# A residual block's last elementwise stage: work moved from VectorE and GpSimd to products with diagonals on TensorE

## The chip, the cores and the metric

The kernel runs on the eight cores of one Trainium2 chip, every core with the same program and without any exchange between them. Each core computes 32 of the 256 output channels of the second convolution, and all of the first layer, which the second one needs. The metric is the device time of one execution in microseconds, set by the slowest core. A core's engines are TensorE (PE in the rows), VectorE (DVE), ScalarE (ACT), GpSimd (POOL) and SyncE (SP), which issues most DMAs; each runs its own list of instructions in order and waits on semaphores.

## The reference

Two layers of the same form, on x of 32 images, 256 channels, 28x28 pixels, in fp32:

```
a   = alpha * (sign((x - beta) / alpha) + beta)           # binary activation
w_b = sign(w - mean(w)) * deviation(w) + mean(w)          # binary weights, per output channel
y   = batchnorm(conv3x3(a, w_b), gamma, beta_bn)          # mean and variance over images and pixels
z   = y + x
out = pos * relu(z) - neg * relu(-z)                      # maxout with two slopes per channel
```

The second layer takes the first one's `out` as its x. The change concerns the last two lines of the second layer alone. With the normalization's slope `scale2` and offset `bias2` per channel, the sum is s = scale2 * conv + x1, and the output is

```
out = (pos - neg) * relu(s + bias2) + neg * (s + bias2)
    = bend2 * relu(s + bias2) + (lin2 * s + linbias2)
```

with `bend2` = pos - neg, `lin2` = neg and `linbias2` = neg * bias2. The relu part is called the bend here, and the part in the second brackets the line.

## The kernel before

The first layer's convolution is done for 32 images one after the other, its batch statistics are then turned into coefficients, and the second layer follows image by image with the first layer's finish. The second layer's results lie on 128 partitions as 4 images x 32 own channels: a *group* (g = 0 to 7) is four images, 128 partitions x 784 pixels of fp32. Of each group, `z2(g)` holds the raw convolution, `x1(g)` the first layer's output, `spare(g, 0)` and `spare(g, 1)` are two free areas of that size; all lie in the tile `conv`. PSUM is two tiles: `prod`, three pairs of banks, and `term`, one pair. `TILE` is half a group, 392 pixels, one bank.

The order of every engine is written out by hand, and semaphores join them. The part that matters begins when TensorE finishes the last group's convolution (`spread2`, L611 and L613):

- VectorE takes the last statistics from PSUM (`statistics2`, L1112) and goes through a serial chain of small operations (`norm_coefficients2`, L1118 to L1131). In its midst a product of TensorE (L676, with the matrix `comb`) adds the four images of each channel, and ScalarE takes a square root (L707). The chain ends in `scale2`, `bias2` and `linbias2`; the semaphore `final_ready` tells of them. Then VectorE makes `diagonal`, a 128x128 fp32 matrix with `scale2` on its diagonal (L1219).
- ScalarE meanwhile copies the last group's convolution out of PSUM (L852).
- Groups 0 to 4 (`ON_VECTOR`): VectorE makes the sum s (L1225), ScalarE the bend (L865), ScalarE (groups 0, 2) or GpSimd (groups 1, 3, 4: `LINE_BY_POOL`, L1365) the line.
- Groups 5 to 7 (`ON_PE`): TensorE makes the sum in PSUM from `diagonal` x `z2` and identity x `x1` (L683, L684), ScalarE the bend and the line from there (L865, L867).
- VectorE puts all eight outputs together in place of `x1`, bend2 * bend + line (L1231), and SyncE stores each as it is ready, 392 KB (L408).

A product over a half group in fp32, 128x128 by 128x392, is one instruction of the program and two MATMUL records in the trace.

Of the kernel before, what the change touches and what calls it, by code (L numbers as in the profile page):

```python
# [17 lines left out]
PIX = SIDE * SIDE  # L18
# [30 lines left out]
ON_PE = [5, 6, 7]  # L49

ON_VECTOR = [g for g in range(QUADS) if g not in ON_PE]

LINE_BY_POOL = [1, 3, 4]

AHEAD = 2
# [24 lines left out]
def binary_resnet_block(nc, x, w1, w2, params, ident16, rows16, const32, out):  # L80
# [5 lines left out]
    with ctx:  # L86
# [3 lines left out]
        def sem(name):  # L90
            return ctx.enter_context(nc.semaphore(name))
# [144 lines left out]
        def final_banks(g):  # L236

            return prod[:, {5: 2, 6: 0, 7: 1}[g], :, :]
# [84 lines left out]
        relu_ready = sem("relu_ready")  # L323
# [12 lines left out]
        on_pe_done = sem("on_pe_done")  # L336
# [16 lines left out]
        def _(sp):  # L353
# [52 lines left out]
            for g in range(QUADS):  # L406
                sp.wait_ge(out_ready, g + 1)
                sp.dma_start(out[g], x1(g)).then_inc(out_stored, 16)  # L408
            sp.wait_ge(out_stored, 16 * QUADS)

        @block.tensor
        def _(pe):
# [273 lines left out]

        @block.scalar
        def _(act):
# [168 lines left out]
            for g in range(QUADS):  # L857
                if g in ON_VECTOR:
                    act.wait_ge(normal_ready, ON_VECTOR.index(g) + 1)
                    bend_in, bend_to, line_to = z2(g), spare(g, 1), spare(g, 0)  # L860
                else:
                    act.wait_ge(on_pe_done, ON_PE.index(g) + 1)
                    bend_in = final_banks(g)[:, :, 0:TILE]
                    bend_to, line_to = (spare(g, k).rearrange("p (r c) -> p r c", r=2) for k in (1, 0))
                last = nc.scalar.activation(bend_to, bend_in, ACT.Relu, bias=bias2)  # L865
                if g not in LINE_BY_POOL:
                    last = nc.scalar.activation(line_to, bend_in, ACT.Identity, bias=linbias2, scale=lin2)  # L867
                last.then_inc(relu_ready, 1)

        @block.vector  # L870
        def _(dve):
# [244 lines left out]
            def norm_coefficients2():  # L1116
# [5 lines left out]
                link(copy(tot2, prod[:, 0, 0, 0:2]))  # L1122
# [97 lines left out]
            for k in range(QUADS + AHEAD):  # L1220
                if k < len(ON_VECTOR):
                    g = ON_VECTOR[k]
                    dve.wait_ge(z2_copied, g + 1)
                    dve.wait_ge(x1_ready, g + 1)
                    stt(z2(g), z2(g), scale2, x1(g), ALU.mult, ALU.add).then_inc(normal_ready, 1)  # L1225
                if k >= AHEAD:
                    g = k - AHEAD
                    dve.wait_ge(relu_ready, g + 1)
                    if g in LINE_BY_POOL:
                        dve.wait_ge(line_ready, LINE_BY_POOL.index(g) + 1)  # L1230
                    stt(x1(g), spare(g, 1), bend2, spare(g, 0), ALU.mult, ALU.add).then_inc(out_ready, 1)  # L1231
# [214 lines left out]
```

## Time and profile before

| | us |
|---|---|
| three timed executions | 440.58, 441.34, 441.29; median 441.29 |
| the profiled execution | 442.38 |
| its span on the slowest core (core 6), first to last instruction | 440.6 |
| spans of the eight cores | 437.5 to 440.6 |
| busy in the span of core 6 | VectorE 394.5, TensorE 366.9, ScalarE 354.5, GpSimd 146.6 |

The span is what the rows below are measured in: their times are microseconds from core 6's first instruction. The last elementwise stage is the stretch from about 417 us to the end, a twentieth of the span, and how busy an engine is over the whole span says little of it. In that stretch the rows are read one by one: which engine's work ends last, and what that work waited for.

### The profile page before, as it was taken

How to read it: one execution, taken by the hardware profiler on the slowest of the kernel's cores; microseconds unless marked ns; L12 is line 12 of the kernel's file. 1: busy time of each engine (PE TensorE's matmuls, PEld its weight loads, DVE VectorE, ACT ScalarE, POOL GpSimd, SP SyncE). 2: the span in 40 equal slices, each digit the busy share in tenths (PEclk: the TensorE clock that was granted, in tenths of full speed). 3: DMA queues.
4: the chain of work that ended last, by engine and by line, in shares of the span. 5: the costliest groups of instructions: out<-in, count | busy, mean ns of one | idle time of the engine just before them, and what ended most of it. 6: DMA issues, size and time to landing. Idle time of an engine off the chain costs nothing. (4 is left out here: it accounts for less than half of the span.)

```text
span 440.6 us, 8391 instructions; the slowest of 8 cores (437.5 to 440.6 us)
## 1 busy us (share of the span) xinstructions
PE 366.9 (83%) x3233; PEld 188.4 (43%) x3233; DVE 394.5 (90%) x617; ACT 354.5 (80%) x477; POOL 146.6 (33%) x172
## 2 busy tenths in 40 slices
PE   0089799999999997999999713879999889888963
PEld 0045345545555553555555301234444444344431
DVE  6679698999999998799999988589999999999686
ACT  1898879789889899898977874889899899899055
POOL 7001734430040400403005003346575565565022
PEclk9999989999999999899999965579999999999968
DMA  7968332423423424242060022767768768750006
GB/s 198 341 206 284 108 113 75 146 78 143 146 84 138 145 75 147 74 146 75 1 219 1 1 31 71 216 209 237 225 185 252 209 166 254 211 170 23 1 36 255
DMA packets 19293, 62.75 MB, mean 142 GB/s; under 512 B 3206, under 2 KB 4022, under 8 KB 19126
## 3 DMA queue, kind: packets, MB, share of 16 engines
q1 hardware_dynamic: 18678, 61.92, 44.7%
q8 instruction: 25, 0.41, 0.4%
q10 hardware_dynamic: 576, 0.30, 0.3%
q14 instruction: 14, 0.11, 0.1%
HBM read 55.79 MB, written 3.21 MB: 134 GB/s over the span
## 5 line engine op out<-in xcount | busy, mean ns | idle before, releaser
L553 PE MATMUL prod<-q,w1t 128*128 128x392 f16 (+3 forms) x1152 | 201.4, 332 | 3.6 <-DVE conv L970 2.3
L553 PEld LDWEIGHTS prod<-q,w1t 128*128 128x128 f16 x1152 | 110.2, 99 | 87.9 <-issue 16.3
L1340 POOL TENSOR_TENSOR late<-late,xs 128x784 f32<-128x784 f32 x32 | 61.3, 1915 | 77.8 <-DVE late L1061 77.8
L774 ACT ACTIVATE q<-late,small 128x784 f16<-128x784 f32 x64 | 66.3, 1035 | 15.6 <-DVE q L1074 7.6
L1061 DVE SCALAR_TENSOR_TENSOR late<-conv,small,prod 128x784 f32<-128x784 int16 x64 | 64.9, 1019 | 8.2 <-PE prod L505 8.1
L985 DVE SCALAR_TENSOR_TENSOR late<-term,small,conv 128x784 f32<-128x784 f32 x60 | 61.6, 1027 | 7.4 <-PE term L505 7.4
L970 DVE SCALAR_TENSOR_TENSOR late<-late,prod 128x784 int16<-128x784 int16 x64 | 61.7, 964 | 7.1 <-ACT late L727 6.5
L776 ACT ACTIVATE w1t<-late,small 128x784 f16<-128x784 f32 x64 | 65.7, 1027 | 0.0
L732 ACT ACTIVATE late<-late 128x784 f32<-128x784 f32 x64 | 54.6, 853 | 11.5 <-DVE late L985 10.2
L978 DVE TENSOR_TENSOR conv<-conv,late 128x1568 int16<-128x1568 int16 x64 | 62.4, 976 | 0.1
L1268 POOL TENSOR_TENSOR vert<-sums 128x420 f16<-128x420 f16 x8 | 7.2, 906 | 164.7 <-ACT sums L756 164.7
L727 ACT ACTIVATE late<-prod 128x784 int16<-128x784 f32 x64 | 52.6, 821 | 11.7 <-PE prod L553 11.7
L697 ACT ACTIVATE q<-xs,small 128x1568 f16<-128x1568 f32 x32 | 54.0, 1687 | 0.0
L568 PE MATMUL prod<-xs,c 128*128 128x392 f32 x96 | 42.9, 575 | 9.7 <-DVE late L1061 8.9
L597 PE MATMUL prod<-q,w2t 128*32 128x378 f16 (+3 forms) x792 | 37.8, 327 | 1.5 <-DVE conv L1089 1.5
L1074 DVE TENSOR_TENSOR q<-q,w1t 128x1568 f16<-128x1568 f16 x32 | 36.9, 1154 | 0.5 <-ACT w1t L776 0.5
L727 ACT ACTIVATE conv<-prod 128x784 int16<-128x784 f32 x32 | 26.2, 820 | 9.5 <-PE prod L553 8.6
L970 DVE SCALAR_TENSOR_TENSOR conv<-conv,prod 128x784 int16<-128x784 int16 x32 | 30.9, 966 | 1.8 <-ACT conv L727 1.7
L568 PEld LDWEIGHTS prod<-xs,c 128*128 128x128 f32 x96 | 18.2, 211 | 27.1 <-DVE late L1061 16.7
L505 PE MATMUL prod<-box,place 64*128 64x392 f16 x132 | 23.6, 366 | 5.2 <-DVE late L1061 4.0
L597 PEld LDWEIGHTS prod<-q,w2t 128*32 128x32 f16 x792 | 19.2, 96 | 14.6 <-issue 3.3
L419 PE MATMUL prod<-c,conv 128*128 128x128 f16 x18 | 2.4, 307 | 21.7 <-DVE conv L1144 21.7
(215 smaller groups left out, 386.6 us busy)
## 6 DMA issues: line engine op xcount, KB each, us to landing
xs<-x SPq DMA_DIRECT2D x32, 784.0 KB, 4.4
xs<-x SPq DMA_DIRECT2D x64, 392.0 KB, 4.4
conv<-late SPq DMA_DIRECT2D x32, 98.0 KB, 4.1
out<-conv SPq DMA_DIRECT2D x8, 392.0 KB, 2.6
conv<-w SPq DMA_DIRECT2D x6, 384.0 KB, 8.7
conv<-w SPq DMA_DIRECT2D x1, 1152.0 KB, 17.8
c<-const ACTq DMA_DIRECT2D x1, 192.0 KB, 10.6
box<-rows SPq DMA_DIRECT2D x2, 85.8 KB
```

What stands on the lines that cost most here:

```text
L553: last = nc.tensor.matmul(prod[:, i, r, 0:TILE].rearrange(rc, c=SIDE)[:, part[0], part[1]], w1c[:, GROUP_CHUNKS * i + c, :], window(n, h, ...
L568: nc.tensor.matmul(prod[:, 1, r, 0:TILE], ident32, xs[:, m % X_SLOTS, 1, TILE * r:TILE * r + TILE], start=True, stop=False)
L597: last = nc.tensor.matmul(z2_bank(g, r)[OWN * j:OWN * j + OWN, 0:TILE].rearrange(rc, c=SIDE)[:, part[0], part[1]], w2t[:, h, tap, :], wind ...
L727: nc.scalar.activation(to.rearrange("p (r c) -> p r c", r=2), prod[:, i, :, 0:TILE], ACT.Copy, scale=1.0 / PACK).then_inc(upper_ready, 1)
L732: nc.scalar.activation(z[:, o, :], z[:, o, :], ACT.Square, accum_out=zsq[:, o, n:n + 1]).then_inc(squared, 1)
L774: nc.scalar.activation(inner(m)[:, o, :, :], late[:, slot, o, :].rearrange(rc, c=SIDE), ACT.Sign, bias=bias_sign[:, o:o + 1], scale=scale_ ...
L776: last = nc.scalar.activation(other_sign[:, m % 2, o * PIX:(o + 1) * PIX], late[:, slot, o, :], ACT.Sign, bias=bias_sign[:, o:o + 1], scal ...
L970: stt(to.rearrange("p (r c) -> p r c", r=2), up.rearrange("p (r c) -> p r c", r=2), -PACK, prod[:, i, :, 0:TILE], ALU.mult, ALU.add).then_ ...
L978: tt(whole, whole, hl[:, n % 2, i - 1, :, :].rearrange("p o f -> p (o f)"), ALU.add).then_inc(ready, 1)
L985: stt(z[:, o, :].rearrange("p (r c) -> p r c", r=2), stat_bank(n)[:, :, 0:TILE], boxval[:, o:o + 1], conv[:, n, o, :].rearrange("p (r c) - ...
L1061: stt(late[:, slot, o, :].rearrange("p (r c) -> p r c", r=2), conv[:, m, o, :].rearrange("p (r c) -> p r c", r=2), scale[:, o:o + 1], prod ...
L1340: tt(late[:, slot, 0, :], late[:, slot, 0, :], xs[:, m % X_SLOTS, 0, :], ALU.add).then_inc(x_added, 1)
```

## The change

The sets of groups are changed. For groups 0, 1 and 2 (`WHOLE_ON_PE`) TensorE builds the whole output: one pair of PSUM banks takes identity x `x1` + diagonal(scale2) x `z2`, which is s; ScalarE writes the bend from it to `spare(g, 1)`; another pair takes diagonal(lin2) x `x1` + diagonal(lin2 * scale2) x `z2` + diagonal(bend2) x bend, and ScalarE adds `linbias2` while it copies that pair to `x1(g)`. Of group 2 ScalarE copies one half and VectorE the other, each stored by itself. Of group 3 (`SUM_ON_PE`) TensorE makes the sum, ScalarE bend and line, VectorE the output. Groups 4 to 7 (`ON_VECTOR`) have sum, line and output by VectorE and the bend by ScalarE. GpSimd has no part left. Two of the new diagonals are made by VectorE ahead of the last statistics, the third by ScalarE after `final_ready`. The four products that need no `scale2` stand ahead of the others, two pairs of them ahead of the product with `comb`; that one now writes `term`.

Semaphores' declarations and some lines that only rename are left out:

```diff
-ON_PE = [5, 6, 7]
-ON_VECTOR = [g for g in range(QUADS) if g not in ON_PE]
-LINE_BY_POOL = [1, 3, 4]
-AHEAD = 2
+WHOLE_ON_PE = [0, 1, 2]
+SUM_ON_PE = 3
+ON_VECTOR = [4, 5, 6, 7]
...
+        made = spare(WHOLE_ON_PE[-1], 0)
+        lin_diagonal, bend_diagonal, slope_diagonal = (made[:, 128 * k:128 * k + 128] for k in range(3))
+        def sum_banks(g):
+            return prod[:, {0: 0, 1: 1, 2: 0, 3: 1}[g], :, :]
+        def out_banks(g):
+            return term if g == WHOLE_ON_PE[1] else prod[:, 2, :, :]
...
         @block.sync
-            for g in range(QUADS):
-                sp.wait_ge(out_ready, g + 1)
+            for k in range(QUADS - 1):
+                if k in (1, 3):
+                    g = WHOLE_ON_PE[k // 2]
+                    sp.wait_ge(whole_out, k // 2 + 1)
+                else:
+                    g = (ON_VECTOR + [SUM_ON_PE])[k // 2 if k < 4 else k - 2]
+                    sp.wait_ge(out_ready, k // 2 + 1 if k < 4 else k - 1)
                 sp.dma_start(out[g], x1(g)).then_inc(out_stored, 16)
-            sp.wait_ge(out_stored, 16 * QUADS)
+            for r in range(2):
+                g, part = WHOLE_ON_PE[-1], slice(TILE * r, TILE * r + TILE)
+                if r:
+                    sp.wait_ge(out_ready, len(ON_VECTOR) + 2)
+                else:
+                    sp.wait_ge(whole_out, len(WHOLE_ON_PE))
+                sp.dma_start(out[g][:, part], x1(g)[:, part]).then_inc(out_stored, 16)
+            sp.wait_ge(out_stored, 16 * (QUADS + 1))
...
         @block.tensor
+            def add_part(banks, weights, of, first=False, end=False):
+                for r in range(2):
+                    last = nc.tensor.matmul(banks[:, r, 0:TILE], weights, of[:, TILE * r:TILE * r + TILE],
+                                            start=first, stop=end)
+                return last
+            def add_z2(g):
+                add_part(sum_banks(g), diagonal, z2(g), end=True).then_inc(sum_done, 1)
+            def add_bend(i):
+                pe.wait_ge(whole_bent, i + 1)
+                add_part(out_banks(WHOLE_ON_PE[i]), bend_diagonal, spare(WHOLE_ON_PE[i], 1), end=True).then_inc(whole_done, 1)
+            first, second, third = WHOLE_ON_PE
+            pe.wait_ge(fin_used, 2 * IMAGES)
+            pe.wait_ge(z2_copied, QUADS - 1)
+            pe.wait_ge(x1_ready, QUADS)
+            pe.wait_ge(slopes_made, 1)
+            add_part(sum_banks(first), ident32, x1(first), first=True)
+            add_part(out_banks(first), lin_diagonal, x1(first), first=True)
             pe.wait_ge(both_ready, 1)
-            nc.tensor.matmul(prod[:, 0, 0, 0:2], comb, both2, start=True, stop=True).then_inc(total_ready, 1)
+            pe.wait_ge(chan_copied, 2 * QUADS)
+            nc.tensor.matmul(term[:, 0, 0:2], comb, both2, start=True, stop=True).then_inc(total_ready, 1)
+            pe.wait_ge(z2_copied, QUADS)
+            add_part(sum_banks(second), ident32, x1(second), first=True)
+            pe.wait_ge(total_used, 1)
+            add_part(out_banks(second), lin_diagonal, x1(second), first=True)
             pe.wait_ge(diagonal_ready, 1)
-            for g in ON_PE:
-                pe.wait_ge(z2_copied, QUADS if g == QUADS - 1 else g + 1)
-                pe.wait_ge(x1_ready, g + 1)
-                for r in range(2):
-                    to, part = final_banks(g)[:, r, 0:TILE], slice(TILE * r, TILE * r + TILE)
-                    nc.tensor.matmul(to, diagonal, z2(g)[:, part], start=True, stop=False)
-                    last = nc.tensor.matmul(to, ident32, x1(g)[:, part], start=False, stop=True)
-                last.then_inc(on_pe_done, 1)
+            add_z2(first)
+            add_z2(second)
+            pe.wait_ge(slope_ready, 1)
+            add_part(out_banks(first), slope_diagonal, z2(first))
+            add_bend(0)
+            add_part(out_banks(second), slope_diagonal, z2(second))
+            add_part(sum_banks(third), ident32, x1(third), first=True)
+            add_bend(1)
+            add_z2(third)
+            add_part(sum_banks(SUM_ON_PE), ident32, x1(SUM_ON_PE), first=True)
+            add_z2(SUM_ON_PE)
+            pe.wait_ge(whole_out, 1)
+            add_part(out_banks(third), lin_diagonal, x1(third), first=True)
+            add_part(out_banks(third), slope_diagonal, z2(third))
+            add_bend(2)
...
         @block.scalar
+            nc.scalar.activation(slope_diagonal, lin_diagonal, ACT.Copy, scale=scale2).then_inc(slope_ready, 1)
+            bend_whole(0)
+            bend_vector(0)
+            bend_whole(1)
+            bend_vector(1)
+            output_whole(0)
+            bend_vector(2)
+            output_whole(1)
+            bend_whole(2)
+            bend_vector(3)
+            g = SUM_ON_PE
+            act.wait_ge(sum_done, len(WHOLE_ON_PE) + 1)
+            nc.scalar.activation(spare(g, 1).rearrange(halved, r=2), sum_banks(g)[:, :, 0:TILE], ACT.Relu, bias=bias2)
+            nc.scalar.activation(spare(g, 0).rearrange(halved, r=2), sum_banks(g)[:, :, 0:TILE], ACT.Identity,
+                                 bias=linbias2, scale=lin2).then_inc(sum_bent, 1)
+            output_whole(2, 1)
...
         @block.vector
             def statistics2(g):
+                if g == QUADS - 1:
+                    ts(lin_diagonal, ident32, lin2, None, ALU.mult)
+                    ts(bend_diagonal, ident32, bend2, None, ALU.mult).then_inc(slopes_made, 1)
...
-            for k in range(QUADS + AHEAD):
...
+            normal(0)
+            normal(1)
+            line(0)
+            normal(2)
+            output_vector(0)
+            line(1)
+            output_vector(1)
+            line(2)
+            normal(3)
+            output_vector(2)
+            line(3)
+            output_vector(3)
+            dve.wait_ge(sum_bent, 1)
+            output(SUM_ON_PE)
+            g = WHOLE_ON_PE[-1]
+            dve.wait_ge(whole_done, len(WHOLE_ON_PE))
+            ts(x1(g)[:, TILE:PIX], out_banks(g)[:, 1, 0:TILE], linbias2, None, ALU.add).then_inc(out_ready, 1)
...
         @block.gpsimd
-            pool.wait_ge(final_ready, 1)
-            for g in LINE_BY_POOL:
-                pool.wait_ge(normal_ready, ON_VECTOR.index(g) + 1)
-                nc.gpsimd.tensor_scalar(spare(g, 0), z2(g), lin2, linbias2, ALU.mult, ALU.add).then_inc(line_ready, 1)
```

The helpers of ScalarE that are not shown: `bend_whole(i)` waits for `sum_done` and writes Relu of the sum banks to `spare(g, 1)`; `bend_vector(i)` does the same from `z2(g)`; `output_whole(i)` waits for `whole_done` and copies the out banks to `x1(g)` with `linbias2` added. On VectorE `normal(i)` makes the sum, `line(i)` the line by one tensor_scalar, `output(g)` bend2 * bend + line.

TensorE's list from the last convolution's end to the first product that needs `scale2`; `c32` holds identity and `comb`, `small` the statistics, `w1t` the diagonal with `scale2`, `conv` the groups' data and the other diagonals. Before:

```order
L611 MATMUL prod<-masks,place2 128x392 [waits box_ready]
L613 MATMUL prod<-box,place2 128x392
L676 MATMUL prod<-small,c32 128x2 [waits both_ready]
L683 MATMUL prod<-conv,w1t 128x392 [waits x1_ready,z2_copied,diagonal_ready]
L684 MATMUL prod<-conv,c32 128x392
```

and in the changed kernel:

```order
L635 MATMUL prod<-masks,place2 128x392 [waits box_ready]
L637 MATMUL prod<-box,place2 128x392
L701 MATMUL prod<-conv,c32 128x392 [waits x1_ready,slopes_made,z2_copied,fin_used]
L701 MATMUL prod<-conv,c32 128x392
L701 MATMUL prod<-conv 128x392 x2
L721 MATMUL term<-small,c32 128x2 [waits chan_copied,both_ready]
L701 MATMUL prod<-conv,c32 128x392 [waits z2_copied]
L701 MATMUL prod<-conv,c32 128x392
L701 MATMUL term<-conv 128x392 [waits total_used]
L701 MATMUL term<-conv 128x392
L701 MATMUL prod<-conv,w1t 128x392 [waits diagonal_ready]
```

Four products of 392 columns now stand between the last product of the convolution and the one with `comb`, and four more between that and the first that needs `scale2`.

The end of TensorE's list in the changed kernel, from group 2's first product (`prod<-conv,c32` is identity x `x1`, `w1t` again scale2's diagonal x `z2`, the others are the made diagonals):

```order
L701 MATMUL prod<-conv,c32 128x392 x2
L701 MATMUL term<-conv 128x392 [waits whole_bent]
L701 MATMUL term<-conv 128x392
L701 MATMUL prod<-conv,w1t 128x392 x2
L701 MATMUL prod<-conv,c32 128x392 x2
L701 MATMUL prod<-conv,w1t 128x392 x2
L701 MATMUL prod<-conv 128x392 [waits whole_out]
L701 MATMUL prod<-conv 128x392 x3
L701 MATMUL prod<-conv 128x392 [waits whole_bent]
L701 MATMUL prod<-conv 128x392
```

Sixteen products stand here; the list before ended with the last of its twelve products of L683 and L684. VectorE's and ScalarE's last instructions of the changed kernel now stand behind this list: the two halves of group 2's output wait for `whole_done`.

VectorE's list from `diagonal` on, before:

```order
L1219 TENSOR_SCALAR w1t<-c32,small 128x128
L1225 SCALAR_TENSOR_TENSOR conv<-conv,small 128x784 [waits x1_ready,z2_copied] x3
L1231 SCALAR_TENSOR_TENSOR conv<-conv,small 128x784 [waits relu_ready]
L1225 SCALAR_TENSOR_TENSOR conv<-conv,small 128x784 [waits x1_ready,z2_copied]
L1231 SCALAR_TENSOR_TENSOR conv<-conv,small 128x784 [waits line_ready,relu_ready]
L1225 SCALAR_TENSOR_TENSOR conv<-conv,small 128x784 [waits x1_ready,z2_copied]
L1231 SCALAR_TENSOR_TENSOR conv<-conv,small 128x784 [waits relu_ready]
L1231 SCALAR_TENSOR_TENSOR conv<-conv,small 128x784 [waits line_ready,relu_ready] x2
L1231 SCALAR_TENSOR_TENSOR conv<-conv,small 128x784 [waits relu_ready] x3
```

and in the changed kernel:

```order
L1307 SCALAR_TENSOR_TENSOR conv<-conv,small 128x784 [waits x1_ready,z2_copied] x2
L1311 TENSOR_SCALAR conv<-conv,prm,small 128x784 [waits normal_ready]
L1307 SCALAR_TENSOR_TENSOR conv<-conv,small 128x784 [waits x1_ready,z2_copied]
L1314 SCALAR_TENSOR_TENSOR conv<-conv,small 128x784 [waits line_ready,vector_bent]
L1311 TENSOR_SCALAR conv<-conv,prm,small 128x784 [waits normal_ready]
L1314 SCALAR_TENSOR_TENSOR conv<-conv,small 128x784 [waits line_ready,vector_bent]
...
L1307 SCALAR_TENSOR_TENSOR conv<-conv,small 128x784 [waits x1_ready,z2_copied]
L1314 SCALAR_TENSOR_TENSOR conv<-conv,small 128x784 [waits line_ready,vector_bent]
L1311 TENSOR_SCALAR conv<-conv,prm,small 128x784 [waits normal_ready]
L1314 SCALAR_TENSOR_TENSOR conv<-conv,small 128x784 [waits line_ready,vector_bent]
L1314 SCALAR_TENSOR_TENSOR conv<-conv,small 128x784 [waits sum_bent]
L1337 TENSOR_SCALAR conv<-prod,small 128x392 [waits whole_done]
```

Of the five sums (L1225, now L1307) four are left, of the eight outputs (L1231, now L1314) five; four lines (L1311) and a half group's copy (L1337) are new.

## Rows read from the trace of the kernel before

**Rows 1.** Chain of waits that ended last, from 415 us; columns: start, duration, engine, tile, line.
```profile
417.56 0.18 PE prod L613
...
422.36 0.06 DVE w1t L1219
...
422.55 1.99 DVE conv L1225 x2
...
433.37 2.91 DVE conv L1231 x3
436.28 0.95 DVEq L86
```

**Rows 2.** Timeline of the serial chain and first products; start, duration, engine, line, idle time.
```profile
417.40 0.33 PE L613 MATMUL prod<-box,place 64*128 64x392 f16 x1
...
419.07 0.21 DVE L1120 SCALAR_TENSOR_TENSOR small<-small 128x1 f32<-128x1 f32 x1
...
419.33 0.38 PE L676 MATMUL prod<-small,c 128*128 128x2 f32 x2 [1.60 <-DVE small L1120]
419.75 0.16 DVE L1122 COPY small<-prod 128x2 f32<-128x2 f32 x1 [0.47 <-PE prod L676]
...
422.36 0.28 DVE L1219 TENSOR_SCALAR w1t<-c,small 128x128 f32<-128x128 f32 x1
...
422.69 1.68 PE L683 MATMUL prod<-conv,w1t 128*128 128x392 f32 x2 [2.97 <-DVE w1t L1219]
```

**Rows 3.** Timeline, VectorE's outputs and GpSimd's lines at the start and the end.
```profile
424.73 1.61 POOL L1365 TENSOR_SCALAR conv<-conv,prm,small 128x784 f32<-128x784 f32 x1 [19.04 <-DVE conv L1225]
...
425.59 1.57 DVE L1231 SCALAR_TENSOR_TENSOR conv<-conv,small 128x784 f32<-128x784 f32 x1
...
431.75 5.47 DVE L1231 SCALAR_TENSOR_TENSOR conv<-conv,small 128x784 f32<-128x784 f32 x5 [0.81 <-POOL conv L1365]
```

**Rows 4.** Timeline of TensorE's product stream, slow at first, then at its end.
```profile
424.16 1.51 PE L684 MATMUL prod<-conv,c 128*128 128x392 f32 x2
...
425.46 1.51 PE L683 MATMUL prod<-conv,w1t 128*128 128x392 f32 x2
...
427.89 0.82 PE L683 MATMUL prod<-conv,w1t 128*128 128x392 f32 x2
...
432.50 0.82 PE L684 MATMUL prod<-conv,c 128*128 128x392 f32 x2
```

**Rows 5.** Windows: length, busy PE, PEld, DVE, ACT, POOL (instructions), granted clock, DMA.
```profile
420.00:422.00 2.00, 0.00 (x0) 0.00 (x0) 1.48 (x10) 0.20 (x1) 0.00 (x0) 0.71 0.00 0
422.00:424.00 2.00, 1.31 (x2) 0.84 (x3) 1.97 (x6) 0.33 (x1) 0.00 (x0) 0.50 0.00 0
...
427.00:428.00 1.00, 1.00 (x3) 0.54 (x3) 1.00 (x2) 1.00 (x2) 0.00 (x0) 0.66 0.00 0
428.00:430.00 2.00, 2.00 (x8) 1.17 (x7) 2.00 (x4) 1.09 (x2) 1.79 (x1) 1.00 0.55 216
```

**Rows 6.** Groups by line and shape: count, busy us, mean ns of one, idle before.
```profile
L1080 DVE TENSOR_SCALAR conv<-conv,small 128x784 f32<-128x784 f32 x8 | 4.9, 616 | 0.0
...
L1089 DVE COPY conv<-term 128x392 f32<-128x392 f32 x4 | 2.2, 550 | 0.0
```

**Rows 7.** The same from 422.3 us to the end.
```profile
L1225 DVE SCALAR_TENSOR_TENSOR conv<-conv,small 128x784 f32<-128x784 f32 x5 | 5.0, 1027 | 0.0
L865 ACT ACTIVATE conv<-conv,small 128x784 f32<-128x784 f32 x5 | 4.6, 942 | 3.8 <-DVE conv L1225 3.8
```

**Rows 8.** DMA issues from 400 us (KB each, median us to landing), of the whole stretch.
```profile
out<-conv SPq DMA_DIRECT2D x8, 392.0 KB, 2.6
conv<-late SPq DMA_DIRECT2D x1, 98.0 KB, 2.1
```

**Rows 9.** SyncE's own waits from 414 us: total, times, longest.
```profile
SPq L86 <- DMA out<-conv: 2.6, 1, 2.6
```

**Rows 10.** The stores' line: count, duration of an issue min/median/max in ns, starts.
```profile
L408 SPq DMA_DIRECT2D out<-conv x8: 332/332/354, 427.2 to 437.3; - x8
```

More of the change, by code:

```diff
@@ L234, in binary_resnet_block @@
         diagonal = w1t[:, 0:256].bitcast(fp32)
-        def final_banks(g):
-            return prod[:, {5: 2, 6: 0, 7: 1}[g], :, :]
+        made = spare(WHOLE_ON_PE[-1], 0)
[4 more added lines that the diff above has]
+            return term if g == WHOLE_ON_PE[1] else prod[:, 2, :, :]
         def box_row(j):
@@ L322, in binary_resnet_block @@
         normal_ready = sem("normal_ready")
-        relu_ready = sem("relu_ready")
+        slopes_made = sem("slopes_made")
+        slope_ready = sem("slope_ready")
+        sum_done = sem("sum_done")
+        sum_bent = sem("sum_bent")
+        whole_bent = sem("whole_bent")
+        whole_done = sem("whole_done")
+        whole_out = sem("whole_out")
+        vector_bent = sem("vector_bent")
+        total_used = sem("total_used")
         out_ready = sem("out_ready")
@@ L335, in binary_resnet_block @@
         diagonal_ready = sem("diagonal_ready")
-        on_pe_done = sem("on_pe_done")
         def split_parts(box_of, tap_of, width, copy, tt, link):
@@ L856, in _ @@
             act.wait_ge(final_ready, 1)
[L857 to L868, printed above, removed]
+            halved = "p (r c) -> p r c"
@@ new lines, in bend_whole, with bend_vector @@
+            def bend_whole(i):
+                g = WHOLE_ON_PE[i]
+                act.wait_ge(sum_done, i + 1)
+                nc.scalar.activation(spare(g, 1).rearrange(halved, r=2), sum_banks(g)[:, :, 0:TILE], ACT.Relu,
+                                     bias=bias2).then_inc(whole_bent, 1)
+            def bend_vector(i):
+                g = ON_VECTOR[i]
+                act.wait_ge(normal_ready, i + 1)
+                nc.scalar.activation(spare(g, 1), z2(g), ACT.Relu, bias=bias2).then_inc(vector_bent, 1)
@@ new lines, in output_whole @@
+            def output_whole(i, parts=2):
+                g = WHOLE_ON_PE[i]
+                act.wait_ge(whole_done, i + 1)
+                nc.scalar.activation(x1(g).rearrange(halved, r=2)[:, 0:parts, :], out_banks(g)[:, 0:parts, 0:TILE],
+                                     ACT.Identity, bias=linbias2).then_inc(whole_out, 1)
+            nc.scalar.activation(slope_diagonal, lin_diagonal, ACT.Copy, scale=scale2).then_inc(slope_ready, 1)
+            bend_whole(0)
+            bend_vector(0)
@@ L1121, in norm_coefficients2 @@
                 dve.wait_ge(total_ready, 1)
-                link(copy(tot2, prod[:, 0, 0, 0:2]))
+                copy(tot2, term[:, 0, 0:2]).then_inc(total_used, 1)
+                dve.wait_ge(total_used, 1)
                 m2, e2 = tot2[:, 0:1], tot2[:, 1:2]
@@ L1219, in _, with normal, line, output @@
             ts(diagonal, ident32, scale2, None, ALU.mult).then_inc(diagonal_ready, 1)
-            for k in range(QUADS + AHEAD):
[L1221 to L1231, printed above, removed]
+            def normal(i):
+                g = ON_VECTOR[i]
+                dve.wait_ge(z2_copied, g + 1)
+                dve.wait_ge(x1_ready, g + 1)
+                stt(z2(g), z2(g), scale2, x1(g), ALU.mult, ALU.add).then_inc(normal_ready, 1)
+            def line(i):
+                dve.wait_ge(normal_ready, i + 1)
+                ts(spare(ON_VECTOR[i], 0), z2(ON_VECTOR[i]), lin2, linbias2, ALU.mult, ALU.add).then_inc(line_ready, 1)
+            def output(g):
+                stt(x1(g), spare(g, 1), bend2, spare(g, 0), ALU.mult, ALU.add).then_inc(out_ready, 1)
+            def output_vector(i):
+                dve.wait_ge(vector_bent, i + 1)
+                dve.wait_ge(line_ready, i + 1)
+                output(ON_VECTOR[i])
+            normal(0)
[15 more added lines that the diff above has]
+            ts(x1(g)[:, TILE:PIX], out_banks(g)[:, 1, 0:TILE], linbias2, None, ALU.add).then_inc(out_ready, 1)
         @block.gpsimd
```

## The prediction, made before the changed kernel was run

> **What bounds the kernel now.** I read the chain of waits first, from its end. The last piece ahead of the closing wait is three outputs of VectorE [rows 1]; before them stand VectorE's sums and, for two stretches, GpSimd's lines. The start of the stage is a serial chain: the last product of the second convolution ends at 417.73, the statistics' second moment at 419.28, the small product that adds the images runs from 419.33, its copy follows at 419.75, and VectorE makes the diagonal at 422.36 [rows 1, 2]. From there VectorE has 13 large operations and is done with the last at 431.75 + 5.47 = 437.22 [rows 3]: 14.9 us, of which 13 x 1.03 = 13.4 is work by the sums' mean [rows 7] and the rest a wait for GpSimd (0.81) and one output that ran beside GpSimd's first line and took 1.57 [rows 3]. What follows is one store: an issue of 0.33 at 437.3 [rows 10], 2.6 until it has landed [rows 9], and 0.4 to the span's end at 440.6.
>
> TensorE is not late today. Its last product, two records that start at 432.50, is over at 433.32 [rows 4], 3.9 ahead of VectorE's end. What the reader should take from that stream is its pace. At the granted clock of 1.00 (2.4 GHz) eight products start from 427.89 to 432.50, which is 4.61 / 7 = 0.658 each; at 0.50 (1.2 GHz) they start 425.46 - 424.16 = 1.30 apart [rows 4, 5]. So the pace doubles with the clock: 0.658 us at 2.4 GHz are 1,579 cycles, four times 392 columns. An fp32 product of half a group costs four passes.
>
> **The change, step by step.**
>
> *VectorE.* It loses one sum and three outputs and gains four lines and a half group's copy. A line is a tensor_scalar over 784 fp32 elements, 0.616 by the nearest row; the copy 0.55 by the copy of half a group out of PSUM [rows 6]. 4 x 1.03 + 4 x 0.62 + 5 x 1.02 + 0.55 = 12.2 instead of 14.9. By itself that would be a gain of 2.7. The two diagonals made ahead of the last statistics are 2 x 0.28 by today's diagonal [rows 2]; they stand where VectorE waits for TensorE's last products anyway, and would cost 0.56 without that cover.
>
> *ScalarE.* Eight bends and two whole outputs at 0.94 [rows 7], a line of 1.0, a half output and the third diagonal: some 11 us, in a stretch that is about 17 long, as the next item shows. It is no bound. GpSimd falls out; nothing waits for it any more.
>
> *TensorE, products ahead of the statistics.* Four products now stand ahead of the small one with the totals, and they must have gone through the engine before it. They can start when the convolution's last product is over, 417.73 [rows 1, 2]. 4 x 0.658 = 2.63, until 420.36. The small product started at 419.33 [rows 2], so the serial chain gets longer by 1.0. Bounds: nothing, if they start earlier behind the convolution or the small one needs less time behind a running stream; 417.73 + 4 x 1.31 - 419.33 = 3.6 at the lower clock. I take 1.0, since today the clock was still 1.00 at that place and fell only within 420 to 422 [rows 5], after the engine had stood almost still since 417.73.
>
> *TensorE, the next four.* They need no scale2 either, and run from about 420.8 to 423.4 beside VectorE's small operations, which end 1.0 later than now, at 423.6. Hidden, with 0.3 to spare. They also leave the engine no pause in which the clock fell today.
>
> *TensorE, what is left.* I count the products behind the diagonal: sums of four groups and outputs of three need 4 x 4 + 3 x 6 = 34, less the eight that went ahead: 26, against 12 before. The first starts 1.0 later than today's 422.69 [rows 2], at 423.7. 26 x 0.658 = 17.1, to 440.8, and the last record reaches 0.16 beyond its slot (0.82 against 0.658), so TensorE ends at 440.95. I then looked for waits in the stream, walking it in pairs of 1.32. The first bend is written at 426.0 (sum at 425.0, ScalarE 0.94) and wanted at 427.65; the second at about 428.0, wanted at 431.6; the third at 435.2, wanted at 439.5; the banks of group 0's output are read by 430 and wanted at 436.9. None binds: TensorE is the bound, without a gap. VectorE would be done by about 436 without it, so its gain of 2.7 is behind that and worth nothing.
>
> *The two half outputs.* Both engines start when TensorE ends. From 0.47 (half of ScalarE's 0.94 [rows 7]) to 0.62, a VectorE line's whole 0.616 [rows 6]; I take 0.55: 441.5.
>
> *The stores.* Group 3's is long on its way. The two halves are issued by SyncE one behind the other, 2 x 0.33 [rows 10], with 0.1 ahead as today: 442.25. A store of 392 KB landed after 2.6, one of 98 KB after 2.1 [rows 8]; 196 KB lies between, nearer the small one, 2.3. With today's 0.4 behind it the span ends at 444.95. Splitting saves about 0.3 in landing and costs 0.33 for the second issue.
>
> Sum: 445.0 against 440.6, 4.4 us longer. The profiled execution took 442.38 around its span of 440.6, and would take 446.8; the median of the timed ones is 441.29, 1.1 lower, and I forecast on it: 441.29 + 4.4 = 445.7.
>
> **A rule that speaks against this sum.** The Trainium skill, page "TensorE: Matmul & The Clock Gate", section "Back-to-back issue gap", says that in a real kernel consecutive products overlap, so that 512 columns sustain about 131 ns instead of the 216 of its formula for one alone. An estimate by that page is 4 x 392 / 512 x 0.131 = 0.40 for one of our products, and 26 would end at 434.3. The rows say 0.658 and follow the clock, so I go by them, and carry the other outcome as the second rival.
>
> **The rivals.**
>
> *TensorE at its lower clock.* Today the clock fell in 420 to 422 and came back in 427 to 428 [rows 5], five microseconds into the stream. For it: 2.6 us of fp32 products in the chain may not keep the clock up, and it may fall all the same. Against: nearly no pause is left, and today it rose under just such products. A like stretch of 5 us at 1.31 instead of 0.658 leaves 2.5 us of work undone: 444.95 + 2.5 = 447.4, or 448.2 on the median; more if the small product is held up too.
>
> *VectorE still sets the end (faster than before).* Today it does. If a product took much less than 0.658, since now two in a row use the same weights where before they changed with every product, TensorE would be out of the way. VectorE would end at 423.6 + 0.3 + 12.2 - 0.2 = 435.9, and with 3.4 for the last store as today the span would be 439.3, a gain of 1.3: 440.0 on the median. It decides as soon as the 26 take 17.1 - 4.4 = 12.7, that is 0.49 each. For it: nothing in the rows separates weights from columns entirely. Against: the spacing is four times 392 columns at either clock, which leaves no room for weights in it.
>
> *The stream's pace in between, or a start that is earlier than I think, so that loss and gain meet.* Products of 0.50 to 0.53, or several of my small terms wrong by a microsecond each on one side: 441.3. Nothing in the rows speaks for it.
>
> **How the numbers follow.** My forecast 0.79, the lower clock 0.12, VectorE's end 0.05, in between 0.04. About 0.2% (0.9 us) is what a measurement of this kernel can tell from no change. Faster 0.05; same 0.04; slower 0.91. The low end of the unknown terms is no delay of the chain (-1.0), landing in 2.1 (-0.2), no second issue (-0.3), half outputs in 0.47 (-0.1) and 0.4 for the scatter of the runs: 443.7. The high end is the lower clock, 448.2, which brings all but the two faster cases in. I give 443.6 to 448.3.
>
> **What would show it.** In the changed kernel's trace the small product should start near 420.4 instead of 419.33, the diagonal be made near 423.4, and the stream of 26 run from 423.7 to 441 at a spacing of 0.658 and a granted clock of 1.00. The chain of waits should end in TensorE's products and a half output, with VectorE and ScalarE idle ahead of those. I am wrong if the spacing is under 0.5, if the clock falls to 0.50 in the stream, or if a stall of TensorE before one of its three bends is seen.

## The result, and the profile after

The changed kernel takes 445.25 us (median of four runs, 444.45 to 446.25) against 441.31 for the kernel before in the same comparison: ratio 1.0094, 95% interval 1.0081 to 1.0108. It is slower by 3.9 us; forecast were 4.4, 445.7 us.

The two profiled spans differ by 2.8 only, 443.4 against 440.6. That is because the slowest core reached the last stage at another time. I therefore measure the *stage*: from the start of the convolution's last product (L613 before, L637 after) to the span's end. Before it is 440.6 - 417.40 = 23.2 [rows 2], after 443.4 - 416.22 = 27.2, a difference of 4.0 that agrees with the timed one. On the eight cores of the two executions it is 23.0 to 23.3 before and 27.1 to 27.5 after, though within one execution they reach it up to 3.2 us apart. Up to the last store the cores agree closely: from that product to the start of VectorE's last instruction core 0 takes 439.46 - 415.79 = 23.67, core 7 takes 437.26 - 413.58 = 23.68.

The changed kernel's chain of waits, its pieces from the last convolution's end (start, duration, what); it answers to [rows 1]:

```profile
416.38 0.17 PE prod L637
416.55 2.83 PE prod L701 x8
419.38 0.13 PE term L721 x2
...
422.14 0.29 DVE w1t L1302
...
422.47 5.53 PE prod L701 x16
428.01 1.32 PE term L701 x4
...
431.96 7.92 PE prod L701 x24
439.87 0.03 issue
439.90 0.62 DVE conv L1337
```

Where VectorE's outputs and GpSimd's lines stood, TensorE's products stand without a gap from 422.47 to 439.87, and only the half output and the store come after them. VectorE, which set the end before, now waits; the longest waits of the stretch (engine, line, for whom: total, times, longest):

```profile
DVE conv L1314 <- ACT conv L924: 3.4, 1, 3.4
...
DVE conv L1314 <- ACT conv L945: 1.7, 1, 1.7
...
DVE conv L1337 <- PE prod L701: 1.1, 1, 1.1
```

The timeline answers to [rows 2, 4]: the small product, its copy, the diagonal, the first and last late products, the two half outputs, the stores.

```profile
419.21 0.28 PE L721 MATMUL term<-small,c 128*128 128x2 f32 x2
...
419.53 0.16 DVE L1204 COPY small<-term 128x2 f32<-128x2 f32 x1 [1.44 <-PE term L721]
...
422.47 2.90 PE L701 MATMUL prod<-conv,w1t 128*128 128x392 f32 x8 [0.24 <-DVE w1t L1302]
...
430.48 1.48 PE L701 MATMUL term<-conv 128*128 128x392 f32 x4
...
431.79 1.48 PE L701 MATMUL prod<-conv,w1t 128*128 128x392 f32 x4
...
439.89 0.59 ACT L929 ACTIVATE conv<-prod,small 128x392 f32<-128x392 f32 x1 [2.13 <-PE prod L701]
439.90 0.62 DVE L1337 TENSOR_SCALAR conv<-prod,small 128x392 f32<-128x392 f32 x1 [1.07 <-PE prod L701]
440.51 0.81 SPq L432 DMA_DIRECT2D out<-conv  x2
```

A pair of products is 431.79 - 430.48 = 1.31 apart, 0.655 each, as before. The granted clock stays at 1.00 in every window, also in the one that held the fall before [rows 5] (columns as there):

```profile
418.00:420.00 2.00, 2.00 (x9) 1.26 (x8) 0.49 (x4) 0.08 (x1) 0.00 (x0) 1.00 0.00 0
420.00:422.00 2.00, 2.00 (x7) 0.95 (x5) 1.48 (x10) 0.20 (x1) 0.00 (x0) 1.00 0.00 0
```

### The profile page after: what moved, and what is told of

It is laid out like the page before. It is cut to its first block and busy times, and to the rows that moved or that the text cites. A ratio compares the mean times of both kernels' runs of the same rounds, so it can differ in the third digit from the quotient of the medians.

```text
span 443.4 us, 8479 instructions; the slowest of 8 cores (440.8 to 443.4 us)
## 1 busy us (share of the span) xinstructions
PE 376.2 (85%) x3277; PEld 194.6 (44%) x3277; DVE 392.5 (89%) x620; ACT 353.7 (80%) x477; POOL 139.7 (32%) x169
## 5 line engine op out<-in xcount | busy, mean ns | idle before, releaser
L577 PE MATMUL prod<-q,w1t 128*128 128x392 f16 (+3 forms) x1152 | 198.4, 329 | 3.6 <-DVE conv L1049 2.3
L783 ACT ACTIVATE late<-prod 128x784 int16<-128x784 f32 x64 | 52.6, 822 | 11.2 <-PE prod L577 11.1
L592 PE MATMUL prod<-xs,c 128*128 128x392 f32 x96 | 42.0, 564 | 9.7 <-DVE late L1140 9.0
L1153 DVE TENSOR_TENSOR q<-q,w1t 128x1568 f16<-128x1568 f16 x32 | 37.8, 1180 | 0.5 <-ACT w1t L832 0.5
L783 ACT ACTIVATE conv<-prod 128x784 int16<-128x784 f32 x32 | 26.2, 820 | 8.5 <-PE prod L577 7.4
L592 PEld LDWEIGHTS prod<-xs,c 128*128 128x128 f32 x96 | 17.9, 207 | 26.8 <-DVE late L1140 16.6
L529 PE MATMUL prod<-box,place 64*128 64x392 f16 x132 | 23.4, 360 | 6.0 <-DVE late L1140 4.7
```

The source lines that it names most:

```text
L577: last = nc.tensor.matmul(prod[:, i, r, 0:TILE].rearrange(rc, c=SIDE)[:, part[0], part[1]], w1c[:, GROUP_CHUNKS * i + c, :], window(n, h, ...
L592: nc.tensor.matmul(prod[:, 1, r, 0:TILE], ident32, xs[:, m % X_SLOTS, 1, TILE * r:TILE * r + TILE], start=True, stop=False)
L783: nc.scalar.activation(to.rearrange("p (r c) -> p r c", r=2), prod[:, i, :, 0:TILE], ACT.Copy, scale=1.0 / PACK).then_inc(upper_ready, 1)
```

## Experiments

All numbers of a stage are taken as above, on the slowest core of one profiled execution each; times are medians, each compared with the kernel before on the same chip. The eight cores of one execution differ by 0.1 to 0.8 us in the stage, so a few tenths between two stages say nothing by themselves.

**One early pair ahead of the totals.** Does the longer serial chain cost anything by itself?

```diff
             add_part(sum_banks(first), ident32, x1(first), first=True)
-            add_part(out_banks(first), lin_diagonal, x1(first), first=True)
             pe.wait_ge(both_ready, 1)
             ...
+            add_part(out_banks(first), lin_diagonal, x1(first), first=True)
             pe.wait_ge(z2_copied, QUADS)
```

> The changed kernel with one early pair of products ahead of the small product with the totals instead of two; the other pair stands behind it. Stage = from the start of the convolution's last product to the span's end: 27.2 us in the changed kernel (416.22 to 443.4), 23.2 before. Theory 1, TensorE's whole list binds: 34 products of 0.658 and the small one have to go through it without a gap, wherever the eight early ones stand. One pair (1.32) fits into the 1.5 that TensorE would otherwise stand still, so the small product starts 1.93 behind the stage's start instead of 2.99 and the diagonal is made 1.0 earlier, but the other three pairs then end only at 6.25 and the first late product starts where it does now: stage 27.2, no change. Theory 2, as the prediction's sum has it, the delay of 1.0 in the serial chain is a cost of its own: stage 26.2, 0.2% faster than the changed kernel.

Measured: 445.43 us, 1.0087 (1.0070 to 1.0103) of the kernel before, and a stage of 442.9 - 415.93 = 27.0. The timeline of this run:

```profile
415.93 0.33 PE L637 MATMUL prod<-box,place 64*128 64x392 f16 x1
...
418.28 0.16 DVE L1204 COPY small<-term 128x2 f32<-128x2 f32 x1 [0.47 <-PE term L720]
...
420.89 0.28 DVE L1302 TENSOR_SCALAR w1t<-c,small 128x128 f32<-128x128 f32 x1
...
422.13 2.80 PE L701 MATMUL prod<-conv,w1t 128*128 128x392 f32 x8
```

The totals' copy comes 2.35 behind the stage's start, where the changed kernel had 3.31, and the diagonal 4.96 behind it instead of 5.92: the chain is 1.0 shorter. The first late product starts at 6.20 against 6.25: nothing has been won, and the 1.0 that theory 2 expected is not there. TensorE's list of 34 products is what fills the stage, and moving a pair of them from ahead of the small product to behind it only moves the place where it is paid.

**No early product.** What do the early ones buy?

```diff
-            add_part(sum_banks(first), ident32, x1(first), first=True)
-            add_part(out_banks(first), lin_diagonal, x1(first), first=True)
             pe.wait_ge(both_ready, 1)
             ...
+            pe.wait_ge(total_used, 1)
+            pe.wait_ge(diagonal_ready, 1)
+            add_part(sum_banks(first), ident32, x1(first), first=True)
+            add_part(out_banks(first), lin_diagonal, x1(first), first=True)
             add_part(sum_banks(second), ident32, x1(second), first=True)
-            pe.wait_ge(total_used, 1)
             add_part(out_banks(second), lin_diagonal, x1(second), first=True)
-            pe.wait_ge(diagonal_ready, 1)
             add_z2(first)
```

> The changed kernel with all eight early products behind the one wait for the diagonal, so that TensorE stands still during the serial chain as in the kernel before. Theory 1 with the clock: the chain is as short as before, the diagonal is ready 5.24 behind the stage's start, 34 products follow, 22.4 us at full clock, and as the granted clock falls to 0.50 in the pause and comes back some 5 us into the stream, 2.5 more: stage 33.7, 6.5 longer than the changed kernel's 27.2 (about 451.7 us, 1.5%). Theory 1 without a fall of the clock: 31.2. Theory 2, the delay of the chain is what costs: 26.2.

Measured: 452.71 us, 1.0248 (1.0233 to 1.0263), 11.2 above the kernel before, where the changed kernel is 3.9 above it; stage 450.3 - 416.23 = 34.1, 0.4 more than theory 1 with the clock gave, while 31.2 and 26.2 are far off. In this run's windows (columns as above) the clock falls as it does in the kernel before:

```profile
419.00:420.00 1.00, 0.00 (x0) 0.00 (x0) 0.65 (x5) 0.20 (x1) 0.00 (x0) 0.71 0.00 0
420.00:421.00 1.00, 0.00 (x0) 0.00 (x0) 0.83 (x6) 0.00 (x0) 0.00 (x0) 0.50 0.00 0
...
424.00:426.00 2.00, 2.00 (x5) 1.05 (x4) 1.07 (x2) 0.00 (x0) 0.00 (x0) 0.50 0.00 0
426.00:427.00 1.00, 1.00 (x4) 0.55 (x3) 0.00 (x0) 0.00 (x0) 0.00 (x0) 0.87 0.08 16
```

and its product stream begins slowly: the first two pairs of products start 424.52 - 421.78 = 2.74 apart, the next 426.70 - 424.52 = 2.18.

```profile
421.78 2.95 PE L701 MATMUL prod<-conv,c 128*128 128x392 f32 x4 [3.07 <-DVE w1t L1302]
...
424.52 2.34 PE L701 MATMUL prod<-conv 128*128 128x392 f32 x4
426.70 1.48 PE L701 MATMUL prod<-conv,c 128*128 128x392 f32 x4
```

At the changed kernel's clock pairs are 1.31 apart, so these two are 4.92 - 2.62 = 2.3 late. The stage's 6.9 more are 34 products from 5.55 on instead of 26 from 6.25 (8 x 0.658 - 0.70 = 4.6), and these 2.3 for the clock. So the early products do two things: they use time in which TensorE stood still, and they keep the clock up.

**Four products fewer.** How far behind TensorE is the next work? Group 2's output lacks its line here; the bend product opens the banks.

```diff
-            add_part(out_banks(third), lin_diagonal, x1(third), first=True)
-            add_part(out_banks(third), slope_diagonal, z2(third))
-            add_bend(2)
+            pe.wait_ge(whole_bent, 3)
+            add_part(out_banks(third), bend_diagonal, spare(third, 1), first=True, end=True).then_inc(whole_done, 1)
```

> The changed kernel with four of the 26 late products left out: group 2's output lacks its line, lin2 * s; its bend is still added. Theory 1, TensorE binds, read to the end: it is done 2.63 earlier, at 21.0 behind the stage's start, but then group 3's output comes last: its sum is ready at 19.7 as now, ScalarE needs 1.9 for bend and line, VectorE 1.03, and VectorE's half of group 2 stands behind that, ending at 23.2; with 2.9 for the store the stage is 26.1, only 1.1 shorter than 27.2. TensorE alone, with nothing close behind it: 24.5. Rival, the end is set by ScalarE or by the stores: 27.2.

Measured, in one execution: 444.9 us, stage 443.1 - 416.51 = 26.6. The order at the end is as theory 1 read it, group 3's output and VectorE's half of group 2 behind it:

```profile
437.04 1.00 ACT L944 ACTIVATE conv<-prod,small,prm 128x784 f32<-128x784 f32 x1
437.93 0.59 ACT L928 ACTIVATE conv<-prod,small 128x392 f32<-128x392 f32 x1
438.07 1.03 DVE L1313 SCALAR_TENSOR_TENSOR conv<-conv,small 128x784 f32<-128x784 f32 x1 [1.66 <-ACT conv L944]
439.03 0.62 DVE L1336 TENSOR_SCALAR conv<-prod,small 128x392 f32<-128x392 f32 x1
```

VectorE ends at 439.65, 23.1 behind the stage's start (23.2 expected). The stage is 0.5 longer than expected: the two halves' stores are now issued right behind group 3's 392 KB, and they land after 2.8, against 2.0 in the changed kernel. Of 2.6 us taken from TensorE only 0.6 shows; on the eight cores the stage is 26.5 to 26.9, below every core of the changed kernel, so the rival's 27.2 is out, and so are the 24.5 of TensorE alone. The change has a second bound close behind the first: a sum that TensorE makes late still needs ScalarE twice and VectorE once.

**The kernel before, without GpSimd.** One part of the change alone: the lines of groups 1, 3 and 4 by VectorE.

```diff
                     if g in LINE_BY_POOL:
+                        dve.wait_ge(normal_ready, ON_VECTOR.index(g) + 1)
+                        ts(spare(g, 0), z2(g), lin2, linbias2, ALU.mult, ALU.add).then_inc(line_ready, 1)
                         dve.wait_ge(line_ready, LINE_BY_POOL.index(g) + 1)
...
-                nc.gpsimd.tensor_scalar(spare(g, 0), z2(g), lin2, linbias2, ALU.mult, ALU.add).then_inc(line_ready, 1)
```

> The kernel before with the lines of groups 1, 3 and 4 made by VectorE, ahead of their outputs, instead of GpSimd; nothing else of the change. If VectorE's work is the bound before, it gets three lines more, 3 x 0.68, and loses the wait of 0.81 for GpSimd and the 0.55 that one output took longer beside it: stage 23.2 + 0.7 = 23.9, 442.0 us. If the waits for GpSimd were the bound: 22.4, 440.5. If neither binds: 23.2.

Measured: 441.71 us, 0.9997 (0.9987 to 1.0006) of the kernel before: no difference, neither the 0.7 more of the first case nor the 0.8 less of the second. The stage is 439.2 - 415.72 = 23.5, 0.3 longer in the profiled execution and within the scatter of the cores. GpSimd's three lines were worth nothing that can be measured: the 2.0 that VectorE spends on them now it lost before, in the wait of 0.81, the 0.55 of a longer output [rows 3], and about 0.7 of a second one that my expectation left out. It is the first of the row of five in [rows 3], and it ran beside GpSimd's last line:

```profile
428.21 4.42 POOL L1365 TENSOR_SCALAR conv<-conv,prm,small 128x784 f32<-128x784 f32 x2 [1.87 <-DVE conv L1225]
...
431.75 1.69 DVE L1231 SCALAR_TENSOR_TENSOR conv<-conv,small 128x784 f32<-128x784 f32 x1 [0.81 <-POOL conv L1365]
```

VectorE ends 19.82 behind the stage's start before and 19.95 in this run: it sets the end in both. Here a line takes VectorE 0.68, and outputs back to back come 3.90 / 4 = 0.98 apart:

```profile
431.05 0.68 DVE L1232 TENSOR_SCALAR conv<-conv,prm,small 128x784 f32<-128x784 f32 x1
431.77 3.90 DVE L1234 SCALAR_TENSOR_TENSOR conv<-conv,small 128x784 f32<-128x784 f32 x4
```

**The last output whole.** What does its splitting in two halves bring?

```diff
-            output_whole(2, 1)
+            output_whole(2)
...
-            for r in range(2):
-                g, part = WHOLE_ON_PE[-1], slice(TILE * r, TILE * r + TILE)
...
+            g = WHOLE_ON_PE[-1]
+            sp.wait_ge(whole_out, len(WHOLE_ON_PE))
+            sp.dma_start(out[g], x1(g)).then_inc(out_stored, 16)
...
-            ts(x1(g)[:, TILE:PIX], out_banks(g)[:, 1, 0:TILE], linbias2, None, ALU.add).then_inc(out_ready, 1)
```

> The changed kernel with group 2's output made whole by ScalarE and stored at once, in place of two halves by two engines and two stores. Stage = from the start of the convolution's last product to the span's end, 27.2 us in the changed kernel, of which 2.9 lie behind VectorE's half. Theory: ScalarE's whole output takes 0.92 instead of 0.6, one issue of 0.33 is saved, and 392 KB land 0.4 later than 196 KB did (2.4 against 2.0): 27.2 + 0.3 - 0.4 + 0.4 = 27.5. Rival, splitting saves what the sum of the prediction gave it, nearly nothing: 27.2. Rival, both halves were held up by sharing PSUM or the issue: 26.8.

Measured, in one execution: 445.98 us, stage 444.2 - 416.82 = 27.4, 0.2 longer. Between the first theory's 27.5 and the rival's 27.2, which one execution does not tell apart; the third, 26.8, is out.

**Work shared by what the engines hold.** If TensorE is the bound, giving it fewer products should bring the stage down to what VectorE needs. Two groups whole on TensorE, one sum, five groups by VectorE, with lines by GpSimd again, three in the first run and four (0, 2, 3, 4 of `ON_VECTOR`) in the second; engines' orders, banks and the stores' order follow from it:

```diff
-WHOLE_ON_PE = [0, 1, 2]
-SUM_ON_PE = 3
-ON_VECTOR = [4, 5, 6, 7]
+WHOLE_ON_PE = [0, 1]
+SUM_ON_PE = 2
+LINE_BY_POOL = [0, 2, 4]
+ON_VECTOR = [3, 4, 5, 6, 7]
```

> Work shared by what each engine holds: groups 0 and 1 whole on TensorE, group 2's sum on TensorE, five groups by VectorE, with three of their lines by GpSimd, two by VectorE; one early pair of products ahead of the totals. TensorE has 24 products instead of 34, and is done with the last at about 17 behind the stage's start. VectorE has 5 sums, 6 outputs and 2 lines, 12.0 us at the spacing of 0.96 and 0.71 seen in the trace, from 5.24 on. Theory, the stage ends with the engine that has most: VectorE at 17.5 to 18, with 3.4 for the store a stage of 21.4, against 23.2 before and 27.2 in the changed kernel: 439.7 us, 0.4% faster than before. Rival, GpSimd's lines slow VectorE's operations beside them (one took 1.57 instead of 1.03 before): up to 0.55 for each of three lines, stage 23.0, no change from before. Rival, products are no burden and the loss came from elsewhere: 27.

> As the one before, with four lines by GpSimd and one by VectorE, and the sum of group 2 made by TensorE ahead of the whole groups' second halves, so that its bend and line do not come last. VectorE 11.3 us of work from 5.24 on, done by 16.5; TensorE's last product at 16.8, ScalarE's output of group 1 at 17.7; stage 20.7, 438.9 us, 0.55% faster than before. If GpSimd holds VectorE up by 0.55 a line, VectorE ends at 18.7 and the stage is 22.1: 440.3.

> As the one before, with group 1's output in two halves, by ScalarE and VectorE, each with its own store, as the change does for its last group. If splitting saves 0.3 us of making and 0.4 of landing and costs an issue of 0.33: stage 0.3 to 0.4 shorter than without it, 438.6 us; if it saves nothing: the same.

Measured: 441.73 us, 0.9996 (0.9987 to 1.0006) with three lines by GpSimd; 442.16, 1.0007 (0.9999 to 1.0016) with four; 442.17, 1.0010 (1.0001 to 1.0019) with the last output split as well. The loss of the change is gone, and the gain did not come. The first one's stage is 439.2 - 416.29 = 22.9, as its rival had it. The second's is 23.3, where 20.7, or 22.1 with GpSimd in the way, was expected: both cases missed. The third's is 23.4, so splitting the last output saved nothing. The trace shows where the time goes (GpSimd's lines, and VectorE's line and output beside them, in the run with three):

```profile
422.68 1.61 POOL L1459 TENSOR_SCALAR conv<-conv,prm,small 128x784 f32<-128x784 f32 x1 [18.07 <-DVE conv L1295]
423.45 1.25 DVE L1299 TENSOR_SCALAR conv<-conv,prm,small 128x784 f32<-128x784 f32 x1
...
425.75 3.44 POOL L1459 TENSOR_SCALAR conv<-conv,prm,small 128x784 f32<-128x784 f32 x1 [1.46 <-DVE conv L1295]
...
430.11 3.10 POOL L1459 TENSOR_SCALAR conv<-conv,prm,small 128x784 f32<-128x784 f32 x1 [0.92 <-DVE conv L1295]
...
433.31 1.98 DVE L1302 SCALAR_TENSOR_TENSOR conv<-conv,small 128x784 f32<-128x784 f32 x2 [0.81 <-POOL conv L1459]
```

A line took GpSimd 1.61 once and then 3.44 and 3.10, and VectorE's own line beside it 1.25 instead of 0.68; at the end VectorE waits 0.81 for GpSimd, as it did before [rows 3]. VectorE ends at 433.31 + 1.98 = 435.29, 19.0 behind the stage's start instead of 17.5 to 18, and the stores take 3.9 behind that instead of 3.4. The Trainium skill, page "SBUF — State Buffer", section "SBUF: two separate sides", says that VectorE and GpSimd share one pair of SBUF ports, that an operation of GpSimd, or one of VectorE in a two-port mode or with two inputs from SBUF, holds it for the whole instruction, and that the other one blocks. By that page one of the two pays wherever such operations meet. The rows agree in that both engines have longer operations where they run together; which one held what, they do not show.

**The same without GpSimd.** So I took its lines away, gave four to VectorE and one to ScalarE, and ordered the work so that outputs start early. Against the changed kernel:

```diff
-WHOLE_ON_PE = [0, 1, 2]
+WHOLE_ON_PE = [0, 1]
-SUM_ON_PE = 3
+SUM_ON_PE = 2
-ON_VECTOR = [4, 5, 6, 7]
+ON_VECTOR = [6, 7, 4, 5, 3]
...
             add_z2(first)
-            add_z2(second)
+            add_z2(SUM_ON_PE)
             pe.wait_ge(slope_ready, 1)
             add_part(out_banks(first), slope_diagonal, z2(first))
+            pe.wait_ge(whole_bent, 1)
+            add_part(sum_banks(second), ident32, x1(second), first=True)
+            add_z2(second)
             add_bend(0)
             add_part(out_banks(second), slope_diagonal, z2(second))
             ...
             add_bend(1)
```

> No line by GpSimd: groups 0 and 1 whole on TensorE (24 products with group 2's sum), five groups by VectorE with four lines by itself and one by ScalarE, one early pair ahead of the totals, and the work ordered so that outputs start early. VectorE has 5 sums, 6 outputs at 0.96 and 4 lines at 0.71, 13.4 from 5.24 on: done by 18.8; ScalarE 13 operations of 0.9 and TensorE 16 products behind the diagonal, done by 18 and 17. Theory, that two runs with GpSimd's lines missed because those lines took up to 3.4 each and slowed VectorE beside them: with none, the engines end as their lists say, 18.8 behind the stage's start and a stage of 22.5 (23.2 before, 22.9 and 23.3 with GpSimd's lines): 441.0, 0.15% faster than before. Rival, that the crowd of stores at the end was what cost: their last four are issued as close together here, stage 23.0 to 23.3 and no gain.

Measured: 439.79 us, 0.9956 (0.9940 to 0.9973) of the kernel before, 1.6 us faster by the medians, where 441.0 us and 0.15% were expected. Stage 437.5 - 415.79 = 21.7, on the eight cores 21.7 to 22.0. VectorE works from 420.75 to 434.16, 13.4 us, just what its list adds up to, with TensorE's and ScalarE's last pieces close ahead of it:

```profile
428.58 4.11 PE L698 MATMUL prod<-conv 128*128 128x392 f32 x12
...
432.73 0.91 ACT L921 ACTIVATE conv<-prod,small 128x784 f32<-128x784 f32 x1 [0.28 <-PE prod L698]
433.12 1.04 DVE L1307 SCALAR_TENSOR_TENSOR conv<-conv,small 128x784 f32<-128x784 f32 x1
```

It is faster than both kernels. Its rival, that the crowd of stores was the cost, is not out, and the stores hold half of the difference. Behind VectorE's end the stores take 437.5 - 434.16 = 3.3 here, as in the kernel before (3.4), and 3.9 to 4.3 in the three runs with GpSimd. The last four were not issued as close together here as I had expected: the last three start at 432.45, 433.67 and 434.19, in the first run with GpSimd at 434.37, 434.75 and 435.32. So of the 1.2 us between that run's stage and this one 0.6 lie ahead of VectorE's end (19.0 against 18.4) and 0.6 in the stores. And as this version differs from the ones with GpSimd in its order too, how much of either is GpSimd's and how much the order's was not taken apart.

## Why the prediction was right, and where its steps missed

Point by point, from the stage's start, the forecast's numbers less 417.40:

| step | forecast | measured |
|---|---|---|
| small product with the totals starts | 3.0 | 2.99 |
| first late product | 6.3 | 6.25 |
| one product at clock 1.00 | 0.658 | 0.655 to 0.66 |
| TensorE's last product ends | 23.55 | 23.65 |
| half outputs done | 24.1 | 24.3 |
| span's end | 27.55 | 27.2 |

The bound is the one that was forecast; the sum came out 0.35 too long in the stage because two small misses of +0.1 each stand against one of -0.55 in the stores.

- *TensorE becomes the bound, without a gap.* Shown by the chain of waits and by the run with four products fewer. VectorE's gain of 2.7 was worth nothing, as forecast: it waits 3.4, 1.7 and 1.1.
- *The clock stays up.* Shown; the rival that let it fall needed the pause which the early products fill, and the run without them has both the pause and the fall.
- *The delay of the chain, +1.0.* The size was right, its place in the sum was not. I booked it as a cost of its own in front of 26 products. The run with one pair ahead removes the delay and gains nothing: the true count is 34 products and the small one, in a row. Both give the same sum only because the early products happen to fill the chain to within 0.24 us, which is luck.
- *The stores.* This is the term that was mis-sized, 3.45 against 2.9. I put the second issue (0.33) and then a full landing of 2.3 behind it, but the landing of the profile counts from the issue's start: the last store before was issued at 437.3 and the wait for it, 2.6, began when the 0.33 of the issue were over [rows 9, 10], so it landed 2.9 after its start, where the median of the eight is 2.6 [rows 8]. In the changed kernel the second half's issue takes 0.43 and its store lands 2.1 after that issue's start, which leaves 1.7 to wait. The halves' landings, 1.9 and 2.1, are also no longer than the 2.1 of 98 KB that I took as a lower bound; that transfer goes from one tile to another (`conv<-late`) and is no store of the output [rows 8]. After, SyncE's wait for the last store is (total, times, longest):

```profile
SPq L84 <- DMA out<-conv: 1.7, 1, 1.7
```

- *The half outputs* took 0.59 and 0.62 instead of 0.55.
- *VectorE's list* I summed at 1.03 for each operation; back to back they come 0.98 apart and a line takes 0.68 instead of 0.62. And of what VectorE lost to GpSimd in the kernel before I had read the wait and one long output, not the second one of 1.69. It did not matter while TensorE was the bound.
- *The second rival* did not come about: two products in a row with the same weights are 0.655 apart, as those with changing weights were (0.658). At 2.4 GHz that is 1,572 cycles, against 4 x 392 = 1,568, so four passes of 392 columns are the whole price. Its condition was also worked out wrong: at 0.49 a product the span would end where it ended before; for VectorE to set the end at 439.3 TensorE must be 5.65 earlier than in my sum, (17.1 - 5.65) / 26 = 0.44. The estimate of 0.40 for a product was by the Trainium skill, page "TensorE: Matmul & The Clock Gate", section "Back-to-back issue gap"; the trace disagrees.
- *The profiled execution* was forecast at 446.8 and took 445.16. Most of that gap is no matter of the sum: its slowest core reached the stage 1.2 earlier than the slowest core before, and the cores of one execution are up to 3.2 apart there.

## What to carry to other kernels

Price work on the engine that receives it before counting what the giver saves: a group's sum costs TensorE four fp32 products, 2.6 us, a whole group ten, 6.6, where VectorE needs about 1.0 and 2.6, so TensorE paid off here only for what fits into its idle time. When an engine's list has become the bound, shortening a wait in the midst of it gains nothing; count the list from the point where the engine is first free. Work that TensorE can do beside a serial chain pays a second time where it keeps the clock up.

## What the runs showed that I had not expected

GpSimd's help was worth nothing here: three lines given to VectorE left the kernel before unchanged (0.9997), and beside other work one line took GpSimd between 1.0 and 3.4 us, and VectorE's outputs beside such lines up to 1.69 instead of 1.03. And the fall of the clock in a pause of the serial chain costs about 2.3 us of a stream of fp32 products that follows, visible once TensorE is the bound; in the kernel before the same fall was there [rows 5] and hidden behind VectorE, whose row of five last outputs waits for GpSimd alone [rows 3].
